# A two-branch graph network on one core: the last dense pairs in couples, and dense layer 1 in high and low parts beside the preparation

## The chip, the core and the metric

The kernel runs on one core of a Trainium2 chip. TensorE (PE), VectorE (DVE), ScalarE (ACT), GpSimd (POOL) and SyncE (SP, here only a queue of transfers) work side by side, each through its own list in order, and wait for each other by semaphores. The metric is the device time of one execution in microseconds (us); less is better.

## What is computed

```python
def reference(x, src, dst, edge_attr_2, ...):          # x: 50000 x 128, 12500 edges, dst sorted
    # first branch, Chebyshev layers
    h = tanh(layer(x, W1, b1))                          # 256 wide
    for _ in range(3): h = tanh(layer(h, W2, b2))
    x = layernorm(x + layer(h, W3, b3))
    # layer(h): hn = h * dinv; agg = segment_sum(hn[src], dst); [h, -(agg * dinv)] @ W + b
    # second branch, three GIN layers
    h = x
    for i in range(3):
        msg = relu(h[src] + edge_attr @ Wl[i] + bl[i])
        h = leaky((h + segment_sum(msg, dst)) @ W[i] + b[i])
    return layernorm(x + h)
```

At most 12500 of the 50000 nodes receive an edge. The kernel computes every node as if it received none (the dense work), computes the receiving nodes, one slot for each edge, properly (the sparse work), and overwrites the rows of those nodes in the output at the end.

## The kernel before

**Dense work.** The nodes are taken in 49 pairs (`PAIRS`) of blocks of 512 nodes, q = 0 and 1. `dense(k, l, q)` is layer l of 0 to 4 of the first branch, `gin(k, sub, q)` step sub of 0 to 4 of the second: turn in, three products with leaky ReLU, turn back and add. Each is one *slot*, ten slots make a pair, q alternates. A layer goes TensorE, ScalarE (tanh), and where it is *split* also a copy `high` rounded to fp32r on ScalarE (L1244) and the rest `low` on VectorE (L1653). A layer not split uses plain f32 products: two instructions of TensorE for each. `SPLIT_FIRST` names the split layers of the pairs below `FIRST` = 34, `SPLIT_LATER` those from there on; both are (2, 3). Layer 0 has its input split beforehand (`split_x`).

A gin step 1 to 3 goes TensorE (L1013), ScalarE (bias, L1257), VectorE (leaky ReLU, L1661), in place in one tile `y_t` and one PSUM bank for each q, so the next step of the same q waits for the one before. `norm1` and `norm2` are the layer norms of the two branches: statistics (L1587), 13 small chained instructions, then the scaling of eight 128x128 tiles on VectorE (L1615).

**Preparation.** Beside pairs 0 to 33 the tables of the edges are made: "runs" (VectorE, 25 chunks loaded by SP, pairs 2 to 5), "columns" at pair 6 (GpSimd: 100 indirect puts and 200 indirect gathers, L884 and L879), then 25 times "gather_x" (eight indirect gathers, from pair 20 on, one block for every 3.5 slots) and "store_x" twelve slots later. SP holds `load_x`, `load_y`, `store_y`, `store_out` and `store_x` (L724) in one list; `store_x(c)` waits for `gather_x(c)`.

**Sparse work.** 25 slot blocks (`BLOCKS`) in eight phases: L1 to L4 beside dense pairs 34 to 48, then L5, G1, G2, G3 beside the gin slots of pairs 20 (`EARLY`) to 48. A phase needs all rows of the one before in memory before its gathers start. A block's part has steps gather, in (turn, scan), mm, new, back, rows, and in L5 and G3 `norm_slots`, whose steps for two or four blocks run on VectorE and whose scaling (`scale_rows`, L1381) on ScalarE.

**The order.** `whole_plan` writes one list of pieces, and each engine carries out its own share of it in this order. `spread` deals the sparse parts among the slots by weights: `SLOTS` for a part with in, mm or back of a block, `GAP` for one without. The last 60 slots (`TAIL_SLOTS`, six pairs) have no sparse part. `with_norms` puts one step of each norm behind every piece, and puts all that is left at once where a load needs the buffer:

```python
        if what == "load_y" and pending("norm2", y_before(at[0])):
            put("norm2", None)
```

**The end.** GpSimd scatters `last_rows` into the output, 25 blocks of four indirect puts (L884), in order behind its last gather. Block b waits until the pairs whose rows it overwrites are stored (`pairs_due`), the last block for all 49 (`out_done`).

In G1, `come_in` on TensorE turns the slots' own rows into bank pb, `back` turns the chain's rows into the same bank (L1008), and ScalarE empties it (L1270, L1362).

## Time and profile before

| | us |
|---|---|
| median of three runs | 3108.41 (3106.94 to 3113.32) |
| the profiled execution | 3105.48 |
| its span, first to last instruction | 3103.7 |
| mean granted TensorE clock | 0.963 |

| share of the span | PE | PE weight load | DVE | ACT | POOL |
|---|---|---|---|---|---|
| busy | 91% | 59% | 64% | 61% | 44% |

A share is over the whole span, which has stages of different kinds. So the stages are what is to be read, each with its own bound, and in them what ended each wait. Matmuls are pipelined: their starts tell the rate, their lengths don't.

### The profile page before, as it was taken

To read this page: it belongs to the slowest core of one execution; us is meant where nothing else is said; L and a number is where in the kernel's file an instruction comes from. 1 tells how busy PE (TensorE), PEld (TensorE's weight loads), DVE (VectorE), ACT (ScalarE), POOL (GpSimd) and SP (SyncE) were. 2 spreads that over 40 slices of the span, in tenths; PEclk is the share of its full clock that TensorE was granted. 3 is DMA by queue.
4 is the path that set the end of the run, shared out by engine and by line. 5 is a ranking of instruction groups with operands and counts; after the bars stand their busy time and mean duration, and the time that the engine had idled before them with its cause. 6 is when DMAs were issued, how large, how long until landed. Compare 5 with 4: busy or idle time off the path is not lost. (4 is left out here: it accounts for less than half of the span.)

```text
span 3103.7 us, 37813 instructions
## 1 busy us (share of the span) xinstructions
PE 2814.2 (91%) x11458; PEld 1837.7 (59%) x11458; DVE 1986.5 (64%) x5289; ACT 1902.8 (61%) x3226; POOL 1371.6 (44%) x1339
## 2 busy tenths in 40 slices
PE   8789999999999999999999998999886988987664
PEld 5556666666666655578767776777443554543321
DVE  4777666676666733266656664565787657777765
ACT  5456666666666677667766766776555666765542
POOL 0006777777770000144324423341653554756584
PEclk9899999999999999999999999999998999998877
DMA  2232222235452265456646664665774777974432
GB/s 71 73 92 58 75 53 59 69 87 165 144 157 73 62 208 198 165 190 209 216 151 215 205 197 162 207 214 187 238 232 135 229 233 210 310 236 141 131 103 75
DMA packets 462534, 483.52 MB, mean 156 GB/s; under 512 B 45564, under 2 KB 378641, under 8 KB 462330
## 3 DMA queue, kind: packets, MB, share of 16 engines
q1 hardware_dynamic: 414332, 388.95, 40.3%
q0 software_dynamic: 48000, 92.14, 10.6%
q8 instruction: 94, 1.54, 0.2%
q14 instruction: 108, 0.88, 0.1%
HBM read 251.34 MB, written 229.80 MB: 155 GB/s over the span
## 5 line engine op out<-in xcount | busy, mean ns | idle before, releaser
L879 POOL DMA_INDIRECT got<-h_tab,h_idx x400 | 414.0, 1035 | 997.8 <-DMA h_tab<-new_rows 525.5
L1240 ACT ACTIVATE h_t<-mm,b_s 128x512 f32<-128x512 f32 x784 | 494.8, 683 | 430.8 <-PE mm L1013 429.5
L1013 PE MATMUL mm<-h_t,w_s 128*128 128x512 f32 x1176 | 532.9, 594 | 1.1 <-ACT h_t L1240 1.1
L1653 DVE TENSOR_TENSOR low<-h_t,high 128x1024 fp32r<-128x1024 f32 x196 | 238.9, 1219 | 366.6 <-ACT high L1244 366.4
L1013 PEld LDWEIGHTS mm<-h_t,w_s 128*128 128x128 f32 x1176 | 216.8, 192 | 225.3 <-issue 220.1
L1013 PE MATMUL mm<-high,w_hi 128*128 128x512 f32 (+1 forms) x784 | 344.8, 440 | 0.0
L1013 PE MATMUL mm<-high,w_lo 128*128 128x512 f32 (+1 forms) x784 | 310.3, 396 | 0.0
L1661 DVE SCALAR_TENSOR_TENSOR y_t<-y_t 128x512 f32<-128x512 f32 x294 | 201.8, 686 | 153.0 <-ACT y_t L1257 151.4
L879 POOL DMA_INDIRECT got<-g_tab,g_idx x200 | 216.7, 1083 | 166.3 <-DMA g_tab<-new_rows 66.5
L1013 PE MATMUL mm<-y_t,wg_s 128*128 128x512 f32 (+1 forms) x348 | 199.5, 676 | 89.3 <-DVE y_t L1661 75.2
L1681 DVE TENSOR_TENSOR_SCAN agg<-keep,agg,pa 128x512 f32<-128x512 bf16 x125 | 159.7, 1278 | 145.4 <-PE pb L1003 144.7
L1013 PE MATMUL mm<-low,w_hi 128*128 128x512 f32 (+1 forms) x784 | 215.6, 397 | 9.8 <-DVE low L1653 9.8
L884 POOL DMA_INDIRECT node_tab<-scatter_val,scatter_idx x100 | 105.2, 1052 | 254.4 <-DVE src_idx L1527 224.2
L1289 ACT ACTIVATE scaled<-got,coef 128x256 f32<-128x256 f32 (+1 forms) x500 | 202.0, 484 | 16.6 <-DMA got<-h_tab,h_idx 16.6
L1244 ACT ACTIVATE high<-h_t 128x1024 fp32r<-128x1024 f32 x196 | 207.2, 1057 | 6.2
L1311 ACT ACTIVATE agg_hi<-agg 128x1024 fp32r<-128x1024 f32 x75 | 79.5, 1060 | 171.7 <-DVE agg L1681 171.7
L1013 PEld LDWEIGHTS mm<-low,w_hi 128*128 128x128 f32 x784 | 147.7, 189 | 47.7 <-DVE low L1653 12.2
L1013 PEld LDWEIGHTS mm<-high,w_hi 128*128 128x128 f32 x784 | 148.4, 189 | 45.3 <-issue 16.3
L1013 PEld LDWEIGHTS mm<-high,w_lo 128*128 128x128 f32 x784 | 148.3, 189 | 44.8 <-issue 16.3
L1257 ACT ACTIVATE y_t<-mm,bg_s 128x512 f32<-128x512 f32 (+1 forms) x174 | 117.4, 677 | 72.4 <-PE mm L1013 71.5
L1693 DVE TENSOR_TENSOR state_lo<-state,state_hi 128x1024 fp32r<-128x1024 f32 x75 | 91.8, 1225 | 105.0 <-ACT state_hi L1303 105.0
L1013 PEld LDWEIGHTS mm<-y_t,wg_s 128*128 128x128 f32 x348 | 62.7, 210 | 156.9 <-DVE y_t L1661 116.8
(231 smaller groups left out, 6414.8 us busy)
## 6 DMA issues: line engine op xcount, KB each, us to landing
state_x<-new SPq DMA_DIRECT2D x100, 512.0 KB, 5.1
h_tab<-new_rows SPq DMA_DIRECT2D x100, 512.0 KB, 6.0
state<-state_x SPq DMA_DIRECT2D x100, 512.0 KB, 4.3
g_tab<-new_rows SPq DMA_DIRECT2D x100, 256.0 KB, 4.2
x_t<-in_x_turned SPq DMA_DIRECT2D x97, 256.0 KB, 4.3
y_in<-y_tab SPq DMA_DIRECT2D x69, 256.0 KB, 4.3
out_x<-y_in SPq DMA_DIRECT2D x69, 256.0 KB, 2.8
y_tab<-z_rows SPq DMA_DIRECT2D x65, 256.0 KB, 3.1
```

The costliest lines, as they stand in the source:

```text
L879: pool.indirect_dma_start(out=to, out_offset=None, in_=table, in_offset=bass.IndirectOffsetOnAxis(ap=index, axis=0)).then_inc(done, 16)
L884: pool.indirect_dma_start(out=table, in_=of, in_offset=None, out_offset=bass.IndirectOffsetOnAxis(ap=index, axis=0)).then_inc(done, 16)
L1013: last = pe.matmul(to[:, 0:cols], w, m, start=begin and i == 0, stop=end and i == len(weights) - 1)
L1240: last = act.activation(h_t[q][:, i, 0:c], mm[q][i][:, 0:c], ACT.Tanh, bias=bias[:, i:i + 1])
L1244: last = act.activation(high[q][:, :, 0:c], h_t[q][:, :, 0:c], ACT.Copy)
L1257: act.activation(y_t[q][:, 0:c], bank[:, 0:c], ACT.Identity, bias=bg_s[:, sub - 1:sub]).then_inc(u_ready, 1)
L1289: last = act.activation(scaled[q][:, j, 0:width], got[q][:, j, 0:width], ACT.Copy, scale=coef[:, t:t + 1])
L1311: act.activation(agg_hi[q][:, :, :], agg[q][:, :, :], ACT.Copy).then_inc(agg_high, 1)
L1653: dve.tensor_tensor(out=low[q][:, :, 0:c], in0=h_t[q][:, :, 0:c], in1=high[q][:, :, 0:c].bitcast(f32), op=ALU.subtract).then_inc(h_low, 1)
L1661: dve.scalar_tensor_tensor(out=y_t[q][:, 0:c], in0=y_t[q][:, 0:c], scalar=SLOPE, in1=y_t[q][:, 0:c], op0=ALU.mult, op1=ALU.max).then_inc(g ...
L1681: last = dve.tensor_tensor_scan(agg[q][:, i, :], keep[:, SB * b:SB * (b + 1)], msg[q] if ph in GIN else bank[:, :], agg[1 - q][:, i, SB - ...
L1693: dve.tensor_tensor(out=state_lo[q][:, :, :], in0=state[q][:, :, :], in1=state_hi[q][:, :, :].bitcast(f32), op=ALU.subtract).then_inc(stat ...
```

## The change

Dense layer 1 is split too in the pairs below 34. From pair 35 on (`COUPLED`), pairs go in couples: twenty slots, in which step sub of the two pairs follow each other, the second pair with its own tile (`z_t`) and its own PSUM bank (`mm[q][1]`). `norm2` of a couple is one chain of small instructions over both pairs, and from pair 20 on its scaling is done by ScalarE (`scale_out`). L5, G1 and G2 are dealt over the slots of pairs 20 to 34, G3 over the couples. The parts of the last two blocks of a phase get weights of their own (`DRAINED`). In G1 the own rows are turned into bank `mm[0][1]`, TensorE's wait for `chain_rows_ready` and `back`'s wait for `copied` go, and ScalarE empties the own and chain banks before the messages.

```diff
-SPLIT_FIRST, SPLIT_LATER = (2, 3), (2, 3)
+SPLIT_FIRST, SPLIT_LATER = (1, 2, 3), (2, 3)
+COUPLED = PAIRS - 14
+DRAINED = {L1: 0.5, L2: 0.5, L3: 0.5, L4: 0.5, L5: 0.1, G1: 0.1, G2: 0.1, G3: 0.4}
+DRAIN = 2
...
+def couple_slot(k, at):
+    sub, at = divmod(at, 4)
+    out = [("gin", k + at // 2, sub, at % 2)]
+    if (sub, at) == (0, 0):
+        out.append(("norm2", k - 1 if k == COUPLED else k - 2))
+    if sub == 3 and at in (0, 2) and k + 2 < PAIRS:
+        out.append(("load_y", k + 2 + at // 2))
+    if (sub, at) == (4, 3) and k + 2 == PAIRS:
+        out.append(("norm2", k))
+    return out
...
-            yield [p for p in part if 0 <= p[2] < BLOCKS], (SLOTS if inside else GAP)[ph]
+            drain = any(p[0] == "back" and p[2] >= BLOCKS - DRAIN for p in part) or not any(
+                p[0] in ("in", "mm", "back") and p[2] < BLOCKS - DRAIN for p in part)
+            yield [p for p in part if 0 <= p[2] < BLOCKS], (GAP if not inside else DRAINED if drain else SLOTS)[ph]
...
-    slots = [(gin_slot(k, at), []) for k in range(EARLY, PAIRS) for at in range(10)]
-    plan += spread(sparse_parts((L5, *GIN)), slots[:-TAIL_SLOTS])
+    plan += spread(sparse_parts((L5, G1, G2)), [(gin_slot(k, at), []) for k in range(EARLY, COUPLED) for at in range(10)])
+    slots = [(couple_slot(k, at), []) for k in range(COUPLED, PAIRS, 2) for at in range(20)]
+    plan += spread(sparse_parts((G3,)), slots[:-TAIL_SLOTS])
...
+        second = lambda k: k != together(k)[0]
+        gin_bank = lambda k, q: (pc, pd)[q] if k < EARLY else mm[q][1 if second(k) else 0]
+        y_tile = lambda k, q: z_t[q] if second(k) else y_t[q]
+        cb, ob = mm[1][1], mm[0][1]
...
@@ tensor, back
-                    pe.wait_ge(copied, BLOCKS + (min(b + 3, BLOCKS) if ph == G1 else BLOCKS))
+                    pe.wait_ge(scanned, number(G1, 0))
@@ tensor, come_in
-                        wait(pe, chain_rows_ready, b - 2)
-                        turn(pb, own[q], ST, SR)
                         if b == 0:
                             pe.wait_ge(z_evac, 2 * PAIRS)
+                        turn(ob, own[q], ST, SR)
@@ scalar, come_in
-                if ph in GIN:
-                    act.wait_ge(turned, n + 1)
-                    act.wait_ge(scanned, n - 1)
-                    act.activation(msg[q], pa[:, :], ACT.Relu).then_inc(msg_done, 1)
...
                 if ph == G1:
                     act.wait_ge(chain_turned, b + 1)
+                    wait(act, mm_done, 2 * (n - 1))
+                    act.activation(res[q][:, :], ob[:, :], ACT.Copy).then_inc(copied, 1)
                     wait(act, chain_mm, b - 1)
                     act.activation(chain_in[q], cb[:, :], ACT.Copy).then_inc(chain_copied, 1)
+                if ph in GIN:
+                    act.wait_ge(turned, n + 1)
+                    act.wait_ge(scanned, n - 1)
+                    act.activation(msg[q], pa[:, :], ACT.Relu).then_inc(msg_done, 1)
@@ scalar
+            def scale_out(k, q):
+                _, tiles, rows = dense_blocks(k)[q]
+                act.wait_ge(z2_scales, norm_number(k) - EARLY + 1)
+                tile = y_in[q][y_place(k)[0]]
+                for j in range(tiles):
+                    c = (2 * together(k).index(k) + q) * DT + j
+                    last = act.activation(tile[:rows, j, :], tile[:rows, j, :], ACT.Identity,
+                                          bias=d_shift[:rows, c:c + 1], scale=d_rstd[1][:rows, c:c + 1])
+                last.then_inc(ln2_done, 1)
@@ vector, norm2
+                if i == 4 and k >= EARLY:
+                    dve.wait_ge(ln2_done, 2 * k)
...
+                if k >= EARLY:
+                    c = slice(0, len(mine) * DT)
+                    dve.scalar_tensor_tensor(out=d_shift[:, c], in0=d_mean[1][:, c], scalar=-1.0, in1=d_rstd[1][:, c],
+                                             op0=ALU.mult, op1=ALU.mult).then_inc(z2_scales, 1)
+                    return
```

## Rows read from the trace of the kernel before

**Rows 1.** Windows: busy us of PE, PEld, DVE, ACT, POOL (instructions), then clock
```profile
0.00:220.00 220.00, 180.75 (x612) 114.64 (x612) 143.08 (x340) 103.92 (x153) 2.95 (x15) 0.94 0.28 78
...
250.00:1085.00 835.00, 827.97 (x3067) 534.22 (x3066) 562.85 (x1916) 513.81 (x768) 519.46 (x497) 1.00 0.34 92
...
2185.00:2353.00 168.00, 138.22 (x541) 78.10 (x541) 141.98 (x435) 93.75 (x215) 86.73 (x91) 0.96 0.76 228
...
2396.00:2579.00 183.00, 163.86 (x743) 95.62 (x742) 107.91 (x251) 121.25 (x221) 92.15 (x87) 0.98 0.73 219
...
2775.00:2932.00 157.00, 114.29 (x375) 57.70 (x374) 118.69 (x387) 81.58 (x160) 91.08 (x88) 0.86 0.47 138
...
2985.00:3076.00 91.00, 56.84 (x158) 23.99 (x158) 65.21 (x252) 38.67 (x68) 61.02 (x71) 0.85 0.28 87
```

**Rows 2.** Timeline of TensorE beside the preparation: start us, length us
```profile
606.78 0.39 PE L1013 MATMUL mm<-x_lo,w_hi 128*128 128x512 f32 x1
607.01 0.39 PE L1013 MATMUL mm<-x_hi,w_hi 128*128 128x512 f32 x1
...
610.82 7.03 PE L1013 MATMUL mm<-h_t,w_s 128*128 128x512 f32 x16
```

**Rows 3.** Groups, 250 to 1085 us: count, busy us, mean ns, idle before
```profile
L1653 DVE TENSOR_TENSOR low<-h_t,high 128x1024 fp32r<-128x1024 f32 x112 | 137.2, 1225 | 209.3 <-ACT high L1244 209.2
...
L1244 ACT ACTIVATE high<-h_t 128x1024 fp32r<-128x1024 f32 x112 | 118.7, 1060 | 3.5
...
L1648 DVE SCALAR_TENSOR_TENSOR z_t<-mm,b_s,x_t 128x512 f32<-128x512 f32 x57 | 42.6, 748 | 16.9 <-PE mm L1013 16.4
```

**Rows 4.** Timeline of GpSimd beside the preparation, first and last transfers
```profile
244.39 1.85 POOL L884 DMA_INDIRECT node_tab<-scatter_val,scatter_idx  x1 [224.18 <-DVE src_idx L1527]
...
925.71 1.14 POOL L879 DMA_INDIRECT new_rows<-in_x,x_dst_idx  x1 [0.30 <-issue]
```

**Rows 5.** Waits of the SyncE queue, 600 to 1050 us: total, times, longest
```profile
SPq L724 <- DMA new_rows<-in_x,x_dst_idx: 172.7, 24, 12.5
```

**Rows 6.** Timeline of the SyncE queue around 906 us
```profile
906.13 0.37 SPq L724 DMA_DIRECT2D src_dst_x<-new_rows  x1
906.60 1.50 SPq L746 DMA_DIRECT2D y_in<-y_tab  x2
```

**Rows 7.** Timeline of TensorE around 910 us: in brackets the idle time before
```profile
910.80 0.65 PE L1003 MATMUL pc<-ident,y_in 128*128 128x128 f32 x4 [1.25 <-DMA y_in<-y_tab]
```

**Rows 8.** Waits, 60 to 220 us: who for whom, total us, times, longest us
```profile
DVE keep L1413 <- DMA new_rows<-dst_x: 36.6, 20, 6.6
```

**Rows 9.** Waits, 2396 to 2579 us, phase G1
```profile
PE pb L1003 <- ACT new_rows L1362: 17.0, 22, 1.5
```

**Rows 10.** Waits, 2579 to 2609 us, between G1 and G2
```profile
POOL got L879 <- DMA g_tab<-new_rows: 43.6, 1, 43.6
```

**Rows 11.** Timeline of phase G3 around 2851 us: scaling of four slot blocks
```profile
2850.76 6.26 ACT L1381 ACTIVATE last_rows<-last_rows,s_shift,d_rstd 128x128 f32<-128x128 f32 x16 [8.10 <-DVE s_shift L1640]
```

**Rows 12.** Groups, 2985 to 3076 us, the last six pairs
```profile
L1661 DVE SCALAR_TENSOR_TENSOR y_t<-y_t 128x512 f32<-128x512 f32 x33 | 22.8, 691 | 20.0 <-ACT y_t L1257 19.5
...
L1381 ACT ACTIVATE last_rows<-last_rows,s_shift,d_rstd 128x128 f32<-128x128 f32 x20 | 7.9, 479 | 12.8 <-DVE s_shift L1640 12.8
```

**Rows 13.** Timeline around 3050 us: scaling and statistics of pairs
```profile
3049.35 2.25 DVE L1615 TENSOR_SCALAR y_in<-y_in,d_mean,d_rstd 128x128 f32<-128x128 f32 x8
...
3051.52 1.63 DVE L1587 BATCH_NORM_STATS2 d_stats<-x_t 128x6 f32<-128x128 f32 x8
```

**Rows 14.** Timeline of GpSimd, last scatter
```profile
2936.18 1.00 POOL L884 DMA_INDIRECT out_x<-last_rows,scatter_idx  x1 [0.16 <-issue]
...
3060.39 0.96 POOL L884 DMA_INDIRECT out_x<-last_rows,scatter_idx  x1 [0.30 <-issue]
3082.03 0.18 POOL L975 TENSOR_TENSOR carrier<-carrier 1x1 f32<-1x1 f32 x1 [20.68 <-SPq L759]
...
3093.26 0.96 POOL L884 DMA_INDIRECT out_x<-last_rows,scatter_idx  x1 [0.31 <-issue]
```

More of the change, by code:

```diff
@@ L101, in gin_slot @@
     out = [("gin", k, at // 2, at % 2)]
-    if at == 9 and k + 1 in (EARLY, PAIRS):
+    if at == 9 and k + 1 == EARLY:
         out.append(("norm2", k))
@@ L161, in z_before, with together @@
     return k - 1 if k >= FIRST - 1 else k - 2 if k > 1 else None
+def together(k):
+    if k < COUPLED:
+        return [k]
+    k -= (k - COUPLED) % 2
+    return [k, k + 1]
 def y_before(k):
@@ L187, in begin @@
             k, = at
-            steps[what] = [(what, k, i) for i in range(NORM_STEPS + 2)]
+            pairs = together(k) if what == "norm2" else [k]
+            scaled = what == "norm2" and k >= EARLY
+            steps[what] = [(what, k, i) for i in range(NORM_STEPS + (1 if scaled else 2))]
+            steps[what] += [("scale_out", p, q) for p in pairs for q in range(2)] if scaled else []
             if what == "norm1":
@@ L191, in begin @@
             else:
-                steps[what] += ([("out_done", k - 1)] if k else []) + [("store_out", k)]
+                steps[what] += [("out_done", p) for p in (together(k - 1) if k else [])]
+                steps[what] += [("store_out", p) for p in pairs]
             return
@@ L592, in slot_rows, with linear_count, norm_number @@
             return table[base:base + EP, :].rearrange("(b j p) f -> b p j f", j=ST, p=SR)[b]
+        def linear_count(k, sub, q):
+            pairs = together(k)
+            return 6 * pairs[0] + 2 * len(pairs) * (sub - 1) + 2 * pairs.index(k) + q + 1
+        def norm_number(k):
+            return k if k < COUPLED else COUPLED + (k - COUPLED) // 2
         def split_layers(k):
@@ L1083, in gin @@
                 else:
-                    pe.wait_ge(g_ready, 6 * k + 2 * (sub - 2) + q + 1)
+                    pe.wait_ge(g_ready, linear_count(k, sub - 1, q))
                 if sub < 4:
-                    product(bank, [wg_s[:, sub - 1, :]], [y_t[q][:, 0:c]], c).then_inc(g_mm, 1)
+                    product(bank, [wg_s[:, sub - 1, :]], [y_tile(k, q)[:, 0:c]], c).then_inc(g_mm, 1)
                 else:
-                    turn_back(bank, y_t[q], tiles, rows).then_inc(z2_turned, 1)
+                    turn_back(bank, y_tile(k, q), tiles, rows).then_inc(z2_turned, 1)
             def mm_block(ph, b, i):
@@ L1606, in norm_dense @@
                     for q, _, _ in mine:
-                        dve.wait_ge(evacuated, 2 * k + q + 1)
+                        dve.wait_ge(z_evac, 2 * k + q + 1)
                 if i < NORM_STEPS:
-                    norm(v, k, i, mine, tile)
+                    norm(0, k, i, mine, lambda q: z_tile(k, q))
                     return
-                dve.wait_ge(norm_link[v], NORM_STEPS * (k + 1))
-                q, tiles, rows = mine[i - NORM_STEPS]
+                dve.wait_ge(norm_link[0], NORM_STEPS * (k + 1))
@@ new lines, in norm1, with norm2 @@
+                scale_rows(0, *mine[i - NORM_STEPS], z_tile(k, i - NORM_STEPS), ln1_done)
+            def norm2(k, i):
+                mine = [(p, *block) for p in together(k) for block in dense_blocks(p)]
+                tiles = [y_in[q][y_place(p)[0]] for p, q, _, _ in mine]
+                if i == 0:
+                    for p, q, _, _ in mine:
+                        dve.wait_ge(z2_ready, 2 * p + q + 1)
+                if i == 4 and k >= EARLY:
+                    dve.wait_ge(ln2_done, 2 * k)
+                if i < NORM_STEPS:
+                    norm(1, norm_number(k), i, [block[1:] for block in mine], lambda q: tiles[q])
+                    return
+                dve.wait_ge(norm_link[1], NORM_STEPS * (norm_number(k) + 1))
+                if k >= EARLY:
+                    c = slice(0, len(mine) * DT)
+                    dve.scalar_tensor_tensor(out=d_shift[:, c], in0=d_mean[1][:, c], scalar=-1.0, in1=d_rstd[1][:, c],
+                                             op0=ALU.mult, op1=ALU.mult).then_inc(z2_scales, 1)
+                    return
+                scale_rows(1, *mine[i - NORM_STEPS][1:], tiles[i - NORM_STEPS], ln2_done)
@@ L1613, in norm_dense, with scale_rows @@
+            def scale_rows(v, q, tiles, rows, tile, done):
                 for j in range(tiles):
                     c = q * DT + j
-                    last = dve.tensor_scalar(tile(q)[:rows, j, :], tile(q)[:rows, j, :],
-                                             d_mean[v][:rows, c:c + 1], d_rstd[v][:rows, c:c + 1],
-                                             ALU.subtract, ALU.mult)
+                    last = dve.tensor_scalar(tile[:rows, j, :], tile[:rows, j, :], d_mean[v][:rows, c:c + 1],
+                                             d_rstd[v][:rows, c:c + 1], ALU.subtract, ALU.mult)
```

43 lines of the change are left out of this document (21 added, 22 removed).

## The prediction

> **What bounds the kernel now.** First the windows by stage [rows 1]. Beside the preparation (250 to 1085 us) TensorE is busy 828 of 835 us at full clock: it looks like the bound. The 57 sums of layer 4, two to a pair, make 28.5 pairs in it, 29.3 us each [rows 3]. The first 220 us hold six pairs at 36.7 us, with TensorE busy 82% [rows 1]; there VectorE waited 36.6 us for chunks of `dst_x` [rows 8]. Late, TensorE falls to 73% in G3 and 62% in the last six pairs, at clock 0.86 and 0.85, and VectorE is busy 76% and 72% [rows 1].
>
> Next, who is late beside TensorE in the first stage. GpSimd's chain of 500 indirect transfers runs from 244.4 to 926.9 us, 1.37 us each, begun when the tables of "columns" were ready [rows 4]. SP waited 172.7 us in 24 waits for its gathers, inside `store_x` [rows 5], and behind one such store, at 906.1, stands a load of `y_in` issued at 906.6 [rows 6], for which TensorE waited 1.25 us before 910.8 [rows 7]. So at about pair 28 GpSimd's chain already reaches TensorE, through SP's queue. That is the row on which my sum turns.
>
> Last the end. GpSimd's scatter begins at 2936.2, right behind the last gather of G3, and runs through to 3061.4; then it waits 20.7 us for stored dense rows, and its last put starts at 3093.3 [rows 14]. So the end is set by the dense pairs, but only by some 20 us.
>
> **The change, part by part**, against the profiled execution's 3105.5 us.
>
> *Layer 1 split, pairs 0 to 33.* An f32 instruction takes 0.43 us of TensorE (sixteen within 7.03 us, less the 0.16 by which a recorded length of 0.39 runs over the next start), an fp32r one 0.23 (starts 606.78 and 607.01) [rows 2]. Per q eight f32 instructions (3.43 us) give way to twelve fp32r ones (2.78): 0.65 us less, 1.3 us a pair. By TensorE alone that is 28 x 1.3 = 36 us for pairs 6 to 33. Each pair also gets two copies on ScalarE of 1.06 us and two subtractions on VectorE of 1.22 [rows 3]: ScalarE goes from 514/835 = 62% to about 72%, VectorE from 67% to 79% of a 28 us pair. Under that and the strict order I take back half of the gain. But up to pair 28 GpSimd's chain, which does not get shorter, holds TensorE at the same `y_in` load [rows 4 to 7]: what is gained ahead of 910.8 us is waited away there. What is left is pairs 29 to 33, 5 x 0.7 = 4 us. Pairs 0 to 5 are not TensorE's [rows 8]; two more subtractions a pair go partly into VectorE's waits. Bounds -8 (TensorE's gain) and +15 us (12 x 1.22 exposed); I take 0, and since "columns" starts behind them, a shift there moves GpSimd's chain with it. Sum of this part **-4 us**, bounds -36 and +15.
>
> The Trainium skill, "FP8 and Floating Point Precision", TensorE Precision Notes, says that true FP32 takes four passes through the array. By that rule three products in place of one f32 product save a quarter, 0.86 us per q; the rows give 0.65, because an fp32r pass of three costs 0.23 and not 0.215. With the rule TensorE alone would gain 48 us instead of 36, and behind GpSimd's chain 1 us more than I take.
>
> *Scaling of `norm2` from VectorE to ScalarE, from pair 20.* VectorE loses eight tiles, 2.25 us a pair [rows 13]; ScalarE gains eight of 0.39 us (16 in 6.26) [rows 11], 3.1 us. In L5 VectorE is busy 142 of 168 us [rows 1], with some 2.4 pairs there: at most -5, I take **-3 us**. In G1 ScalarE goes from 66% to about 75%.
>
> *G1's banks.* TensorE waited 17.0 us in 22 waits for ScalarE to empty pb [rows 9]. The new bank takes this loop away. TensorE is busy 90% of the phase [rows 1], so most of it can be won; ScalarE's new work gives some back: **-10 us**, bounds -17 and 0. What is late next is TensorE itself.
>
> *Weights.* With G1 and G2 the weights of a phase's last parts fall by 6 x 0.5 = 3.0 of 66.6, in L5 by 1.6 of 34; a weight is worth 230/248.8 = 0.92 slots now and 150/159.6 = 0.94 after. The first three phases take 150 slots for 154.6. GpSimd waits 43.6 us for the last rows between G1 and G2 [rows 10]; some two slots of 1.4 us less in front of them, three times, are 8 us, and the 4.6 slots moved to the couples cost about 1 us each there: **-4 us**, bounds -10 and 0.
>
> *G3 in couples.* G3 has 80 slots instead of 75.4, up to its last gather about 64 instead of 59. Before, 157 us [rows 1]. VectorE loses 2.25 us a pair and half of the small steps, ScalarE gains 3.1. The stop where ScalarE waits 8.1 us for the norms of the slots and then scales for 6.3 [rows 11] stays. A slot's partner is now four slots back. I take **-8 us** for the time up to the last gather, bounds -25 and +10.
>
> *The last six pairs in three couples.* Now 91 us, 15 a pair, for 33 + 3 (shorter) leaky ReLUs; VectorE waits 20.0 us for ScalarE [rows 12]. VectorE is busy 65.2/6 = 10.9 us a pair [rows 1]: eight long operations of 0.69, statistics 1.63, scaling 2.25 [rows 12, 13], and 1.5 of small steps. In a couple half the small steps and no scaling are left, 7.9. ScalarE: (38.7 - 7.9 for slot rows)/6 = 5.1 [rows 1, 12], plus 3.1: 8.2. So 8.2 a pair is the floor and 15 the ceiling. But in a couple without sparse parts `load_y` at its twelfth slot finds `norm2` unfinished: 16 + 4 + 2 + 2 steps against one a slot. All the rest is put at once, four scalings in a row, 6.3 us of ScalarE. I take 11 a pair: 66 us, -25. The last norm, now over 15 tiles and scaled by ScalarE, is longer: before, from the end of this stretch, where the last sum falls, 28 us; after, 30.
>
> But GpSimd's scatter needs from its start to the last put of block 22 125.2 us, then two blocks, 10.5, and 9.5 to the end [rows 14]: with the last four gathers 149 us behind 2932, against 172 now. The dense way takes 51 + 66 + 30 = 147. Both end together, so of 172 us I take off **-23 us** at most and **-21** after their play; bounds -23 and -5.
>
> The Trainium skill, "SBUF - State Buffer", Who interferes with whom, says that a VectorE `tensor_scalar` can take the port pair that GpSimd shares, and that GpSimd's transfers then wait. Here puts take 0.96 to 1.0 us [rows 14] beside such scalings. With the rule the scatter would shorten by some 4 us, a third of one step of my sum.
>
> Sum: -4 - 3 - 10 - 4 - 8 - 21 = **-50 us**, 3055.5 for the profiled execution. It stands 2.9 us below the median of the runs shown; so the median goes to **3058 us**.
>
> **The rivals.**
> (a) *The split pays in full.* TensorE is busy 99% beside the preparation [rows 1]; that speaks for it, the wait at 910.8 [rows 7] against. -36 instead of -4: **3026 us**.
> (b) *ScalarE becomes the bound of the late phases.* It gets 3.1 us a pair in strict order, lumps of 6.3 us, and each now waits for VectorE's chain [rows 11]. G1 -5, weights 0, G3 +8, end -8, the rest -4 - 3: -12, **3096 us**. For it: ScalarE's waits of 8.1 us; against: it was busy 42% of the last 91 us [rows 1].
> (c) *VectorE's work slows GpSimd's chain beside the preparation.* 46 more subtractions stand beside it; at half of 1.22 us held for 75% of them, 21 us later: +17 instead of -4: **3079 us**. For it: GpSimd takes 1.37 us a transfer where 0.95 + 0.30 would be the least [rows 4, 14]; against: VectorE is busy 67% there already.
> (d) *Slower: the path from layer 0 to layer 1 comes open.* Behind layer 0 TensorE has only the other q's six instructions, 1.4 us, where the tanh is now followed by copy and subtraction, 2.28 us. Open in full for both q it costs 4.6 - 1.3 = 3.3 us in each of 34 pairs, +112, with -46 late: **3174 us**. It decides from 2.7 us open a pair on (46/34 + 1.3). Against: layers 2 and 3 do the same today and TensorE stays at 99% [rows 1].
>
> **How the numbers follow.** Forecast 0.50 (its own range 3038 to 3078), (a) 0.16, (b) 0.20, (c) 0.08, (d) 0.06. A measurement tells some 0.2%, 6 us, from no change. Faster: all of the forecast and (a), most of (b) and (c): 0.90; same 0.04, from (b); slower 0.06. The range takes in (a) and (b) with a few us around: 3018 to 3100; what is left out is (d) and the far ends of the bounds.
>
> **What would show it.** In the profile after: SP's waits for the gathers longer than 172.7 us, TensorE waiting for `y_in` or `x_t` around 750 to 910 us by some 15 us in all, and GpSimd's last gather of the preparation within 5 us of 927. In G1 no wait for L1362 and some 6.8 us a block. In the end GpSimd's gap before the last two blocks under 5 us instead of 20.7, and 11 us a pair. Wrong: a first stage that ends 20 us earlier or later than 1048 us, pairs of the couples at over 14 us, or a gap in the scatter of 15 us or more.

## The result, and the profile after

The changed kernel takes 3092.05 us (median of four runs, 3088.79 to 3096.19) against 3109.4 for the kernel before on the same chip: 0.9947 of it, with a 95% interval of 0.9935 to 0.9959. So it is faster by 17 us, inside the range, and a third of the 51 us forecast. The profiled execution took 3096.19 us with a span of 3094.1, against 3103.7 before.

Where the difference lies is seen when each phase is measured from its first scan on VectorE to the first scan of the next, in both traces; the last two rows meet at GpSimd's last gather. Each column is one execution. Four kernels whose program for the first stage is the same (the change, e7, e8, e10) ended it between 1094 and 1103 us, so a few us in that row can be the execution's own:

| stretch | before, us | after, us | difference | forecast |
|---|---|---|---|---|
| start to first scan of L1 | 1081.7 | 1103.4 | +22 | -4 |
| L1 | 241.6 | 241.0 | -1 | 0 |
| L2, L3, L4 | 861.7 | 849.6 | -12 | 0 |
| L5 | 210.7 | 213.7 | +3 | -3 |
| G1 | 213.8 | 196.1 | -18 | -10 |
| G2 | 165.5 | 172.8 | +7 | -4, with L5 and G1 (weights) |
| G3 to its last gather | 159.7 | 161.8 | +2 | -8 |
| scatter, last gather to last put | 158.6 | 145.3 | -13 | -21 |

They sum to -10 us, and the spans differ by 9.6. Three things stand out: the first stage is the largest miss; a gain of 12 us lies where the list of pieces is the same in both kernels; and G2 became longer.

**The first stage.** Windows of the changed kernel, columns as in [rows 1]:
```profile
250.00:1106.00 856.00, 795.09 (x3292) 579.66 (x3292) 623.99 (x1975) 566.46 (x824) 543.82 (x499) 0.96 0.33 90
2409.00:2578.00 169.00, 161.22 (x763) 98.70 (x764) 100.00 (x220) 136.72 (x264) 90.15 (x85) 1.00 0.81 243
2778.00:2935.00 157.00, 110.33 (x384) 59.84 (x383) 106.38 (x321) 92.25 (x192) 89.93 (x87) 0.85 0.46 134
2975.00:3061.00 86.00, 54.55 (x200) 31.69 (x198) 60.83 (x211) 52.78 (x107) 69.02 (x78) 0.82 0.30 99
```
Beside the preparation TensorE stands idle for 61 of 856 us, where it was busy 828 of 835. It had been faster up to there, as two rows of VectorE's timeline show, the sums of layer 4 of the first q in pairs 6 and 19:
```profile
253.47 0.75 DVE L1724 SCALAR_TENSOR_TENSOR z_t<-mm,b_s,x_t 128x512 f32<-128x512 f32 x1
...
617.80 0.75 DVE L1724 SCALAR_TENSOR_TENSOR z_t<-mm,b_s,x_t 128x512 f32<-128x512 f32 x1 [0.84 <-PE mm L1058]
```
Thirteen pairs in 364.3 us are 28.0 a pair. The same sums of the kernel before stand at 250.3 and 633.0: 29.4 a pair. So TensorE gained 1.4 us a pair, and was 15 us ahead at pair 19. Then it stops; waits of TensorE, of VectorE and of SP's queue, 600 to 1110 us (total, times, longest):
```profile
PE pc L1048 <- DMA y_in<-y_tab: 53.4, 5, 33.1
...
DVE x_hi L1620 <- DMA x_t<-in_x_turned: 19.7, 1, 19.7
```
```profile
SPq L769 <- DMA new_rows<-in_x,x_dst_idx: 235.7, 25, 32.0
```
And the timelines of SP's queue and TensorE around the longest of them:
```profile
731.07 0.37 SPq L769 DMA_DIRECT2D src_dst_x<-new_rows  x1
731.55 1.36 SPq L791 DMA_DIRECT2D y_in<-y_tab  x2
```
```profile
736.75 1.11 PE L1048 MATMUL pc<-ident,y_in 128*128 128x128 f32 x4 [33.14 <-DMA y_in<-y_tab]
```
It is the pair of rows on which the prediction turned [rows 6, 7], with 33.14 us of waiting in place of 1.25. SP's wait for the gathers grew from 172.7 [rows 5] to 235.7 us, all of it before 1050 us. But a lead that is waited away would bring the stage to its old end. It ended 22 us later, because GpSimd itself became slower. GpSimd in the changed kernel, first and last transfer of the preparation, and its busy time over the window of both:
```profile
247.56 1.85 POOL L929 DMA_INDIRECT node_tab<-scatter_val,scatter_idx  x1 [227.32 <-DVE src_idx L1587]
...
950.76 0.94 POOL L924 DMA_INDIRECT new_rows<-in_x,x_dst_idx  x1 [0.30 <-issue]
```
```profile
245.00:960.00 715.00, 545.95 (x500) 0.96 0.35 95
```
The kernel before, same window (the clock after the count is TensorE's):
```profile
245.00:960.00 715.00, 523.54 (x500) 1.00 0.36 97
```
The same 500 transfers take 22.4 us longer, the chain begins 3.2 us later, and it ends at 951.7 instead of 926.9 us [rows 4].

**G1.** TensorE is busy 161 of 169 us, at full clock, and its wait for L1362 [rows 9] is gone. The wait of VectorE's scans for ScalarE is not. It is the largest of the phase in the change, 2407 to 2600 us, and as long in total as in the kernel before, 2400 to 2590 us, with a longer longest one:
```profile
DVE agg L1758 <- ACT scaled L1323: 46.1, 24, 4.8
```
```profile
DVE agg L1681 <- ACT scaled L1266: 46.7, 23, 3.0
```
One place in VectorE's timeline in the change, and what ScalarE does there:
```profile
2451.45 1.28 DVE L1758 TENSOR_TENSOR_SCAN agg<-keep,agg,scaled 128x512 f32<-128x512 bf16 x1 [4.76 <-ACT scaled L1323]
```
```profile
2445.86 1.63 ACT L1420 ACTIVATE y_in<-y_in,d_shift,d_rstd 128x128 f32<-128x128 f32 x4
...
2448.35 1.63 ACT L1420 ACTIVATE y_in<-y_in,d_shift,d_rstd 128x128 f32<-128x128 f32 x4
```
L1323 makes the messages for the scans. In this block the two halves of a scaling, 1.63 us each, stand ahead of the message, and the scan waits 4.76 us.

**The end.** The last sums of the dense pairs, and GpSimd's last scatter:
```profile
2985.19 0.68 DVE L1743 TENSOR_TENSOR x_t<-mm,x_t 128x512 f32<-128x512 f32 x1
...
3059.76 1.15 DVE L1743 TENSOR_TENSOR y_in<-mm,y_in 128x512 f32<-128x512 f32 x2
```
```profile
3065.52 0.96 POOL L929 DMA_INDIRECT out_x<-last_rows,scatter_idx  x1 [0.31 <-issue]
3074.49 0.18 POOL L1020 TENSOR_TENSOR carrier<-carrier 1x1 f32<-1x1 f32 x1 [8.01 <-SPq L804]
...
3083.69 0.96 POOL L929 DMA_INDIRECT out_x<-last_rows,scatter_idx  x1 [0.31 <-issue]
```
The last sum of a couple starts at 2985.19, and that of the third couple after it at 3060.4 (the second of the two in its row): 75 us for six pairs, 12.5 each, 11 forecast, 15 before. GpSimd still waits 8.0 us for the stored rows of the last pairs, 20.7 before [rows 14].

### The profile page after: what moved, and what is told of

Same layout as the page of the kernel before. It is cut to its first block and busy times, and to the rows that moved or that the text cites. A ratio compares the mean times of both kernels' runs of the same rounds, so it can differ in the third digit from the quotient of the medians.

```text
span 3094.1 us, 38382 instructions
## 1 busy us (share of the span) xinstructions
PE 2746.9 (89%) x11730; PEld 1900.1 (61%) x11730; DVE 1991.0 (64%) x5036; ACT 2048.2 (66%) x3525; POOL 1393.4 (45%) x1339
## 5 line engine op out<-in xcount | busy, mean ns | idle before, releaser
L1729 DVE TENSOR_TENSOR low<-h_t,high 128x1024 fp32r<-128x1024 f32 x264 | 322.1, 1221 | 333.9 <-ACT high L1291 333.3
L1058 PE MATMUL mm<-high,w_hi 128*128 128x512 f32 (+1 forms) x1056 | 453.5, 430 | 1.6 <-ACT high L1291 1.6
L1058 PE MATMUL mm<-high,w_lo 128*128 128x512 f32 (+1 forms) x1056 | 416.2, 394 | 0.0
L1058 PE MATMUL mm<-low,w_hi 128*128 128x512 f32 (+1 forms) x1056 | 287.6, 395 | 14.3 <-DVE low L1729 14.3
L1058 PE MATMUL mm<-h_t,w_s 128*128 128x512 f32 (+1 forms) x632 | 289.7, 594 | 0.0
L1291 ACT ACTIVATE high<-h_t 128x1024 fp32r<-128x1024 f32 x264 | 279.5, 1059 | 8.4
L1758 DVE TENSOR_TENSOR_SCAN agg<-keep,agg,pa 128x512 f32<-128x512 bf16 x125 | 159.7, 1277 | 138.7 <-PE pb L1048 138.6
L1058 PEld LDWEIGHTS mm<-low,w_hi 128*128 128x128 f32 x1056 | 198.9, 190 | 61.4 <-DVE low L1729 19.7
L1058 PEld LDWEIGHTS mm<-h_t,w_s 128*128 128x128 f32 x632 | 116.0, 192 | 113.1 <-issue 107.9
L1058 PE MATMUL mm<-y_t,wg_s 128*128 128x512 f32 x264 | 146.4, 655 | 30.0 <-DVE y_t L1738 15.3
L1758 DVE TENSOR_TENSOR_SCAN agg<-keep,agg,scaled 128x512 f32<-128x512 bf16 x75 | 96.2, 1283 | 86.0 <-ACT scaled L1323 85.5
L924 POOL DMA_INDIRECT got<-y_tab,y_idx x100 | 105.9, 1059 | 91.3 <-DMA y_tab<-new_rows 36.8
```

Of the source, the lines that this page charges most:

```text
L924: pool.indirect_dma_start(out=to, out_offset=None, in_=table, in_offset=bass.IndirectOffsetOnAxis(ap=index, axis=0)).then_inc(done, 16)
L1058: last = pe.matmul(to[:, 0:cols], w, m, start=begin and i == 0, stop=end and i == len(weights) - 1)
L1291: last = act.activation(high[q][:, :, 0:c], h_t[q][:, :, 0:c], ACT.Copy)
L1729: dve.tensor_tensor(out=low[q][:, :, 0:c], in0=h_t[q][:, :, 0:c], in1=high[q][:, :, 0:c].bitcast(f32), op=ALU.subtract).then_inc(h_low, 1)
L1758: last = dve.tensor_tensor_scan(agg[q][:, i, :], keep[:, SB * b:SB * (b + 1)], msg[q] if ph in GIN else bank[:, :], agg[1 - q][:, i, SB - ...
```

## The experiments

Ratios are to the kernel before on the same chip, with the 95% interval; "one" marks a single execution.

| | what | us | ratio |
|---|---|---|---|
| e1 | before + split | 3128.68 | 1.0066 (1.0043 to 1.0089) |
| e2 | change without split | 3077.24 | 0.9897 (0.9872 to 0.9921) |
| e3 | change, gathers spaced | 3048.35 | 0.9805 (0.9781 to 0.983) |
| e4 | before + G1's banks | 3087.87 | 0.9932 (0.9907 to 0.9957) |
| e5 | before + wider tiles | 3094.34 | 0.9956 (0.9941 to 0.9971) |
| e6 | before + subtractions | 3142.7 | one |
| e7 | change without couples | 3108.01 | 1.0007 (0.9998 to 1.0017) |
| e8 | change, scaling on VectorE | 3061.41 | 0.9848 (0.9824 to 0.9872) |
| e9 | e3 and e8 together | 3021.02 | 0.9718 (0.9693 to 0.9743) |
| e10 | change without `DRAINED` | 3087.65 | 0.9934 (0.9911 to 0.9956) |
| e11 | before, gathers spaced | 3104.07 | 0.999 (0.9979 to 1.0002) |
| e12 | e9 without couples, `DRAINED` | 3043.67 | 0.9798 (0.9773 to 0.9822) |
| e13 | before + statistics | 3109.82 | one |
| e14 | before + copies | 3106.73 | one |
| e15 | before + 512 bytes | 3108.28 | 0.9997 (0.9986 to 1.0008) |
| e16 | before + 32 bytes | 3108.96 | 1.0008 (0.9998 to 1.0019) |
| e17, e18 | before + 96, 352 bytes | 3096.59, 3101.78 | one each, beside one of before at 3112.94 |

### The split of layer 1

```diff
 e1: the kernel before           e2: the changed kernel, the other way round
-SPLIT_FIRST, SPLIT_LATER = (2, 3), (2, 3)
+SPLIT_FIRST, SPLIT_LATER = (1, 2, 3), (2, 3)
...
```
With it goes TensorE's wait for the split weights, which stands in layer 1 where that is split and in layer 2 otherwise.

> The kernel before with dense layer 1 split in pairs 0 to 33 and nothing else. Theory (GpSimd's chain is the bound beside the preparation, through SP's queue, and gets some 22 us longer): the sum of layer 4 of pair 33 falls at about 1070 us as in the changed kernel, the wait of TensorE for y_in is some 30 us near pair 22, and the time is 12 to 22 us above the kernel before. Rival (ScalarE and VectorE are the bound): TensorE's loss is spread over all pairs as waits for high and low, pairs 6 to 19 are not faster than 29.5 us each. Rival two (the loss comes from another part of the change): no slower than before, 0 to -30 us.

> The changed kernel with layer 1 not split beside the preparation. Theory: pair 33 ends at 1048 us again and the time falls by 12 to 22 us, to some 3072 us; the late phases save 31 us at most. Rival (the split pays somewhere): no faster than the changed kernel.

Alone the split makes the kernel 20 us slower: the first scan of L1 comes at 1100 us, against 1082, and TensorE waits 42.3 us for `y_in` (28.4 in one piece), where the kernel before waits 1.3. Without it the changed kernel has that scan at 1080 us, and takes 15 us less. So the split is the part that loses, and it loses in both surroundings. GpSimd's 500 transfers take 542.6 us with it alone and 522.8 us (499 of them in the window) without it. What holds TensorE is GpSimd's chain, and e3 gives it room in the list:

```diff
-        ... divmod(10 * PREP_X + 7 * b // 2, 10) ... ("gather_x", b)
-        ... divmod(10 * PREP_X + 7 * b // 2 + 12, 10) ... ("store_x", b)
+        ... divmod(10 * PREP_X + 4 * b, 10) ... ("gather_x", b)
+        ... divmod(10 * PREP_X + 4 * b + 18, 10) ... ("store_x", b)
```


> The changed kernel with the gathers of x put every 4 slots instead of 3.5 and each store of them 18 slots behind instead of 12, so that SP does not stand at a gather that GpSimd has not finished. Theory: TensorE keeps 28.1 us a pair up to pair 33, which ends at about 1012 us instead of 1070, and the time falls by 45 to 58 us, to about 3040. Rival (ScalarE and VectorE bind once GpSimd doesn't): pair 33 ends at 1040 us or later, and less than 30 us are won. If GpSimd's chain itself then ends past 1010 us, phase L1 starts late and takes part of it back.

> The kernel before with the spacing of the gathers of x alone. Theory (there SP's queue only just reaches TensorE, one wait of 1.3 us): within 6 us of the kernel before. Rival (SP's waits already cost time spread over the stage): 10 us or more faster.

With a block every 4 slots instead of 3.5, and its store 18 slots behind instead of 12, the change's first scan falls to 1054 us, and the kernel gains 44 us. That is a little less than was expected: the last sum of pair 33 falls at 1021 us, not 1012. The two numbers of the edit were not tried apart. TensorE's waits for a transfer in 250 to 1056 us are then:
```profile
PE pc L1048 <- DMA y_in<-y_tab: 8.0, 1, 8.0
```
GpSimd is no faster (its last gather starts at 954.5 us). The arithmetic: the changed kernel goes through a slot in 2.80 us, so its list asks for eight gathers every 9.8 us, while GpSimd at 704 us for 500 needs 11.3 for eight. Four slots are 11.2. In the kernel before, where a slot lasts 2.94 us, the list asked for eight in 10.3 us and GpSimd needed 10.9: nearly in step. That fits e11, where the same edit does nothing that can be told (1077 us for the first scan, ratio 0.999).

### What slows GpSimd

```diff
 e6 (VectorE, layer 0, pairs 0 to 33)
+ for i in range(2):
+     dve.tensor_tensor(out=agg_lo[q][:, i, 0:c], in0=x_t[q][k % 2][:, 0:c],
+                       in1=x_hi[q][:, 0:c].bitcast(f32), op=ALU.subtract)
 e13 (VectorE, same place)
+ for i in range(6):
+     dve.bn_stats(probe[:, q, i, :], x_t[q][k % 2][:, 0:128])
 e14 (ScalarE, layer 0, pairs 0 to 33)
+ for i in range(2):
+     act.activation(agg_lo[q][:, i, 0:c], x_t[q][k % 2][:, 0:c], ACT.Copy)
```


> The kernel before with two more subtractions of 128x512 on VectorE for every block of pairs 0 to 33, of tiles in SBUF and into a tile that nothing reads; TensorE and ScalarE do nothing more. Theory (VectorE's work slows GpSimd's transfers): GpSimd's chain takes some 700 us instead of 682 and its 500 transfers are busy 540 us or more instead of 524. Rival (ScalarE's copies or TensorE's pace do it): 524 us again.

> The kernel before, with six extra statistics of a 128x128 piece of x_t per block in pairs 0 to 33 on VectorE (one input in SBUF each, some 0.2 us, into a tile that nothing reads; about 1.2 us a block, as much as e6 added with subtractions of two SBUF inputs). If any work of VectorE slows GpSimd's indirect transfers: their 500 take about 548 us again between 245 and 960 us, not 523.5, and the first stage ends some 20 us later. If only instructions with two inputs in SBUF (or such that write 2 KB a partition) do it: 523 to 528 us and the stage ends within 8 us of before.

> The kernel before, with two extra copies x_t to agg_lo (128x512, some 0.6 us) per block in pairs 0 to 33 on ScalarE (nothing reads the result). If it is VectorE's subtractions alone that slow GpSimd: 523 to 528 us of transfers. If any traffic in SBUF beside it does (ScalarE's new copies too): 535 us or more, and then e1's and the change's added time is to be shared between the copies and the subtractions.

GpSimd's busy time, 245 to 960 us, first of e6, then e13, then e14:
```profile
245.00:960.00 715.00, 548.61 (x500) 0.98 0.35 94
```
```profile
245.00:960.00 715.00, 528.06 (x500) 1.00 0.36 97
```
```profile
245.00:960.00 715.00, 523.23 (x500) 1.00 0.36 97
```
And what was added in that window, e6, e13 and e14 (count, busy us, mean ns):
```profile
L1653 DVE TENSOR_TENSOR agg_lo<-x_t,x_hi 128x512 fp32r<-128x512 f32 x92 | 59.1, 682 | 0.0
```
```profile
L1654 DVE BATCH_NORM_STATS2 probe<-x_t 128x6 f32<-128x128 f32 x288 | 59.9, 277 | 0.0
```
```profile
L1243 ACT ACTIVATE agg_lo<-x_t 128x512 fp32r<-128x512 f32 x96 | 55.7, 642 | 0.0
```
The three additions are of nearly equal length. 59 us of subtractions lengthen the transfers by 25.1 us; 60 us of statistics by 4.5; 56 us of ScalarE's copies not at all. In nine traces in which VectorE and ScalarE have the work of the kernel before in this stage, the count lies between 517.9 and 525.4 us. So neither VectorE's being busy nor ScalarE's traffic makes the difference; the kind of VectorE's instruction does. The change adds subtractions of the kind of e6, the `low` of layer 1. The 46 of them that the prediction set beside the chain, at 1.225 us [rows 3], are 56 us, and 22.4 us were measured.

e6 also shows the way from there to TensorE without any change of TensorE's own work. Its pace up to pair 19 is that of the kernel before, 29.4 us a pair. Then it waits, 600 to 1110 us:
```profile
PE pc L1003 <- DMA y_in<-y_tab: 26.4, 3, 13.3
```
The first scan of L1 comes at 1111 us, against 1082; in e13, with as much added work on VectorE, it comes at 1087.

The traces show it transfer by transfer as well. GpSimd and VectorE in the kernel before:
```profile
445.33 0.94 POOL L879 DMA_INDIRECT of_src<-node_tab,src_idx  x1 [0.30 <-issue]
446.58 1.92 POOL L879 DMA_INDIRECT of_dst<-node_tab,dst_idx  x1 [0.30 <-issue]
```
```profile
446.44 1.22 DVE L1653 TENSOR_TENSOR low<-h_t,high 128x1024 fp32r<-128x1024 f32 x1
```
The first transfer meets no subtraction and takes 0.94 us. The second begins 0.14 us into one, and ends 0.84 us after the subtraction has ended. The same, counted in that trace over the transfers that begin while a VectorE instruction has more than 0.13 us left:

| VectorE's instruction (kernel before) | its large inputs | transfers | mean, us |
|---|---|---|---|
| `low` | two in SBUF | 74 | 1.46 |
| leaky ReLU of `y_t` | two in SBUF | 24 | 1.15 |
| `x_lo` | two in SBUF | 16 | 1.07 |
| conversion to `x_hi` | one in SBUF | 24 | 1.07 |
| sum `z_t` | one in PSUM, one in SBUF | 22 | 0.95 |
| statistics | one in SBUF | 38 | 0.95 |
| none at all during the transfer | | 82 | 0.95 |

73 of the 74 transfers under `low` end 0.81 to 0.88 us after it, most often 0.82: they stand until the subtraction has ended. The means of the blocking kinds differ with the length of the instruction, 1.22 us for `low` and about 0.7 for the two below it. In e6, 41 transfers that begin under an added subtraction take 1.42 us; in e13, 40 under added statistics take 0.95, so its 4.5 us do not come from these. The writing of the result is not the cause either: the sum `z_t` writes 128x512 numbers to SBUF as the subtraction of e6 does, and holds nothing up. Nor is it two inputs alone, since the conversion has one. Between the kernel before and the change, what the transfers took beyond 0.946 us each grew by 19.7 us for those that ran mostly beside `low` (122 of them before, 172 after), out of 22.4.

The Trainium skill, "SBUF — State Buffer", Who interferes with whom, says that a VectorE instruction with two inputs in SBUF contends with a GpSimd instruction that reads SBUF, and that one with a single input contends only in the modes that take both ports, which `cast` can enter. If an indirect transfer is taken as an instruction that reads SBUF, the traces agree with both: 1.46 us under `low`, 1.07 under the conversion, 0.95 under the statistics. The same section tells of a probe in which `tensor_tensor` did not stall DMA; here it does, and the measurement decides. What within an indirect transfer it is that waits, no run here shows.

### The parts of the late phases

```diff
 e4: the kernel before; also the two moves in ScalarE's come_in that the change's diff shows
-                    pe.wait_ge(copied, BLOCKS + (min(b + 3, BLOCKS) if ph == G1 else BLOCKS))
+                    pe.wait_ge(scanned, number(G1, 0))
...
-                        wait(pe, chain_rows_ready, b - 2)
-                        turn(pb, own[q], ST, SR)
+                        turn(ob, own[q], ST, SR)
```


> The kernel before with the banks and the order of phase G1 alone. Theory: G1 with the gap behind it takes 196 us instead of 213, as in the changed kernel, and the time falls by 12 to 17 us. Rival (the weights of the drained parts and the fewer slots did it): G1 stays above 208 us and the time moves by less than 6 us.

G1's banks alone are worth 21 us. G1 lasts 186.4 us instead of 213.8, and TensorE is busy 158.2 of 160 us: so it now bounds the phase, and more came back than the 17.0 us of waiting for L1362 [rows 9]. The scans' wait for ScalarE, 46.7 us before, is 25.9 us here; whether that comes from the bank or from the two moves on ScalarE was not tried apart. In the change G1 lasts 196.1. The next run tells where the ten went.

```diff
 e8: the changed kernel
-            scaled = what == "norm2" and k >= EARLY
+            scaled = False
...
-                if k >= EARLY:
-                    ... d_shift ... .then_inc(z2_scales, 1)
-                    return
-                scale_rows(1, *mine[i - NORM_STEPS][1:], tiles[i - NORM_STEPS], ln2_done)
+                _, _, tiles_, rows_ = mine[i - NORM_STEPS]
+                scale_rows(1, i - NORM_STEPS, tiles_, rows_, tiles[i - NORM_STEPS], ln2_done)
```


> The changed kernel with the scaling of norm2 back on VectorE from pair 20 on. Theory (ScalarE's eight tiles a pair take back what the bank of G1 won): G1 with the gap takes 186 us instead of 196 as in the kernel with the banks alone, G2 some 4 us less, and the whole is 5 to 15 us faster than the changed kernel, less what the last couples lose to VectorE. Rival (VectorE's relief was worth it): slower by 5 us or more.

With the scaling back on VectorE the changed kernel takes 31 us less, where 5 to 15 were expected. G1 falls to 186.6 us, as in e4, G2 from 172.8 to 162.9, and the scatter from 145.3 to 141.7. The wait of the scans in G1, read as above:
```profile
DVE agg L1751 <- ACT scaled L1323: 29.6, 22, 2.7
```
So the step that I took for -3 us costs 25 us by the profiled executions and 31 by the medians: ScalarE's strict order puts 3.3 us of scaling a pair in front of messages for which VectorE's scans, and behind them the whole chain of a sparse block, are waiting. VectorE had the time free: in G1 of the change it is busy 100 of 169 us.

```diff
 e7: the changed kernel
-COUPLED = PAIRS - 14
+COUPLED = PAIRS            # and the plan of before: L5 to G3 over pairs 20 to 48, all but TAIL_SLOTS
```


> The changed kernel without the couples: L5 to G3 dealt over the slots of pairs 20 to 48 one by one as before, all other parts of the change kept. Theory (the couples save the wait at the end and cost a little in G3): from the last gather to the end 167 us again instead of 156, the whole 5 to 15 us slower than the changed kernel. Rival (the couples win nothing, since GpSimd's scatter follows close behind): within 4 us.

Without couples the changed kernel is as slow as the kernel before: they bring 16 us by the medians, 19 by the ratios. The scatter takes 162.2 us instead of 145.3, and G1 and G2 differ by +6 and -3. In the profiled executions the first stage, whose program is the same, was 9 us shorter here.

```diff
 e10: the changed kernel
-            yield [...], (GAP if not inside else DRAINED if drain else SLOTS)[ph]
+            yield [...], (GAP if not inside else SLOTS)[ph]
```


> The changed kernel with the weights of a phase's last parts as before (no DRAINED). Theory: L5 and G2 to the next phase 2 to 4 us longer each, the whole 0 to 8 us slower. Rival (the filler only moves elsewhere and costs the same there): within 3 us.

The weights do nothing that can be told: 3087.65 against 3092.05 us, with intervals that overlap (0.9911 to 0.9956 and 0.9935 to 0.9959).

### The version that beats both

> The changed kernel with the scaling of norm2 back on VectorE and the gathers of x spaced by 4 slots with their stores 18 slots behind. Theory (the two costs are independent: one in the first stage, one in G1 and later): -44 us from the spacing and -31 from the scaling, 3017 us, faster than both kernels. Rival (they share a bound further on): above 3035 us.

> The kernel before with the split of layer 1, the spacing, the wider tiles and the bank of G1; no couples, no scaling on ScalarE, no weights of drained parts. Theory (single effects add up: tiles -12, bank -20, split with the spacing -36 less what GpSimd's longer chain costs): 3040 us, plus or minus 6. Against the kernel with all of it, 3017 us, this gives the couples' worth when VectorE scales: some 20 us. Rival (the couples are worth nothing then): within 6 us of that kernel.

e9 is e8 with e3's spacing: 3021.02 us, 2.8% below the kernel before. The two gains add up (44 + 31 = 75 expected of 3092, 71 measured). e12 takes the couples and `DRAINED` out of it, and costs 23 us more. That may be more than the 16 to 19 us of e7, as it would be if ScalarE held the couples up there, but the intervals do not part the two. GpSimd's last puts in e9:
```profile
2995.86 0.96 POOL L929 DMA_INDIRECT out_x<-last_rows,scatter_idx  x1 [0.30 <-issue]
2998.42 0.18 POOL L1020 TENSOR_TENSOR carrier<-carrier 1x1 f32<-1x1 f32 x1 [1.59 <-SPq L804]
```
The gap of 20.7 us has shrunk to 1.6: but for these the end is now set by GpSimd's scatter. Early it is again TensorE, busy 791 of 806 us.

### The gain in L2 to L4

```diff
 e5: the kernel before
-        widths = (2 * DT, 2 * DT, GROUP[G3] * ST)
+        widths = (2 * DT, 4 * DT, GROUP[G3] * ST)
+        d_shift = sb("d_shift", [P, 4 * DT])
 e15 to e18: the kernel before, ahead of the tile "got"; 128, 8, 24, 88 numbers
+        pad = sb("pad", [P, 128])
```


> The kernel before with the change's wider norm tiles and its extra small tile (nothing is computed in them), so that the tiles behind them lie at the changed kernel's offsets: no instruction differs. Seen so far: in every kernel with these tiles the fp32r products of phases L2 to L4 start 227 ns apart, in every one without them 234, and the three phases together are 11 us shorter. Theory (where the tiles lie sets the rate of the fp32r products): 227 ns here too, L2 to L4 11 us shorter, GpSimd's chain beside the preparation unchanged, 3090 to 3100 us. Rival (something else of the change does it): 234 ns and no difference from the kernel before.

> The kernel before, with an unused tile of 512 bytes a partition behind the tiles of the norms, so that all tiles behind it lie 512 bytes further. The wider tiles of the change moved them by 352 bytes, and fp32r instructions of TensorE then started every 227 ns instead of 234. If the place modulo 512 bytes decides: still 234 ns and the time of before, 1.000 (0.997 to 1.002). If any move away from the old place does: 227 ns and about 0.996.

> The same with an unused tile of 32 bytes. If the place within 64 bytes decides (352 is 5.5 times 64): 227 ns and about 0.996, as in e5. If it takes a larger offset: 234 ns and 1.000.

> The kernel before with an unused tile of 96 bytes a partition in the same place. 352 is 96 more than 256. If the place modulo 128 or 256 bytes decides: fp32r instructions of TensorE start every 227 ns, as in e5. If not: 234 ns, as with 32 and 512 bytes.

> The kernel before with an unused tile of 352 bytes a partition in the same place: every tile behind it lies exactly where the wider tiles of the change put it. If the place of those tiles is the cause of e5's gain: 227 ns and some 3095 us. If it is something else in e5: 234 ns.

In e5 no instruction differs from the kernel before, only where tiles lie: those behind the tiles of the norms are 352 bytes further on. It gains 12 us, 10 of them in L2 to L4, as the change does. TensorE's timeline in L2, eight starts of fp32r products from the first row to the beginning of the last, in the kernel before:
```profile
1624.65 0.40 PE L1013 MATMUL mm<-high,w_hi 128*128 128x512 f32 x1
...
1626.53 1.09 PE L1013 MATMUL mm<-low,w_hi 128*128 128x512 f32 x4
```
The same in e17, with 96 bytes:
```profile
1618.78 0.39 PE L1014 MATMUL mm<-high,w_hi 128*128 128x512 f32 x1
...
1620.60 1.07 PE L1014 MATMUL mm<-low,w_hi 128*128 128x512 f32 x4
```
And in e16, with 32 bytes:
```profile
1623.02 0.40 PE L1014 MATMUL mm<-high,w_hi 128*128 128x512 f32 x1
...
1624.88 1.09 PE L1014 MATMUL mm<-low,w_hi 128*128 128x512 f32 x4
```
1.88, 1.82 and 1.86 us, or 235, 228 and 233 ns a start. Over L1 to L4 the median distance of such starts, by tile, is 234 or 235 ns in the kernel before and with 512 bytes, 233 to 235 with 32, and 227 for most tiles (232 at most among the fp32r products that follow each other) with 96, with 352 and in e5. So it is the place of the tiles, and a move by 96 bytes does what one by 352 does, while 512 or 32 do next to nothing. Which of the tiles it is, and why, stays open. L2 to L4 take 861.7 us in the kernel before, 862.2 with 512 bytes and 851.1 with 352. The whole time with 352 bytes, 3101.78 us in one execution, is above the 3095 that was expected.

## Why the prediction missed

The measured time lies inside the stated range, but only a third of the forecast gain came, and two terms of the sum had the wrong sign: the split of layer 1 and the scaling on ScalarE. One of the prediction's own signs of being wrong came about as well: the last sums of the first stage fell at 1070 us, 22 after 1048.

**What bounds.** Read rightly: TensorE ahead, GpSimd's chain just behind it, touching it through SP's queue at one load of `y_in`, and the end set by the dense pairs by 20 us. The place at which the first stage would be decided was named, and it was decided there.

**The split, -4 us, measured +15 (e2) to +20 (e1), in the first stage alone +18 to +23.** TensorE's gain was sized well: 1.3 us a pair from rows, 1.1 in e1 (254 to 623 us in its trace for 13 pairs, 28.4 each) and 1.4 in the change, where the tiles' new places help. By the four passes of the Trainium skill, "FP8 and Floating Point Precision", TensorE Precision Notes, the estimate was 1.7 a pair; the traces stay with the rows. Two statements failed. First, "under that and the strict order I take back half of the gain": nothing was taken back; ScalarE and VectorE had room. Second, and this made the sign wrong, the chain "does not get shorter", so that no more than the lead is waited away: its length was taken as unchanged. It got longer, by 22.4 us of transfers, and began 3.2 us later where 0 was taken. The cause is that of rival (c), priced at 21 us later and given a chance of 0.08, on the argument that VectorE was busy 67% there already. What e13 and the single transfers show is that the share of busy time is the wrong measure: the kind of instruction decides, and the change adds just the kind that counts. The last five pairs gave some of it back: the chain ends 25 us later, the stage 22. TensorE waited 53.4 us for `y_in`, where the prediction expected some 15.

**The scaling, -3 us, measured +25 to +31.** This was the second step that failed. VectorE's eight tiles in L5 were not on any path that set the end; ScalarE's were, from G1 on. The figure of 75% busy in G1 was written down (measured 137/169 = 81%) and nothing was drawn from it. It is the mechanism of rival (b), which gave 3096 us and so lies close to the 3092 measured. But it came there by other terms: its -5 for G1 was -18, its +8 for G3 +2, its -8 for the end -13, and it held the first stage at -4. The time agreeing is chance, and without the room given to this rival the range would have ended at 3078.

**G1's banks, -10 us, measured -21 alone.** The mechanism was right. The size was cut for "ScalarE's new work", which is what hit it in the change (-18), and capped by one wait of 17.0 us, while in e4 TensorE came to be busy 99% of the phase.

**The weights, -4 us.** Nothing that can be measured (e10).

**G3 in couples, -8 us, and the end, -21.** Measured together: 16 to 19 us by e7, and 23 where the scaling stays on VectorE (e9 against e12), against 29. Up to the last gather of G3 nothing was gained (159.7 and 161.8 us); all of it is in the scatter. There six pairs took 75 us and not 66; a scaling of 6.3 us stands in one couple between its steps on ScalarE, as foreseen. The 30 us from the last sum to the end were 33.7 (3094.1 less 3060.4). "Under 5 us" was expected of the gap, 8.0 was found. The 4 us that the rule on scalings in the Trainium skill, "SBUF — State Buffer", Who interferes with whom, would have taken off the scatter did not come: from its first put to the end of the last one before the gap GpSimd needed 125.2 us before, and 126.8 after (2939.7 to 3066.5). In the kernel before only nine of the 100 puts began under such a scaling with more than 0.13 us left, and took 0.98 us on average where 0.96 is usual, so there was little to win.

**Rival (a)** gave 3026 us for a split that pays in full. It does, for the most part, once the list leaves room for GpSimd: e3 has its first stage 28 us earlier than before, against the 36 that TensorE alone would have allowed. **Rival (d)** did not occur: TensorE's pace shows no open path between layers 0 and 1.

**Not in the forecast at all** were the 12 us in L2 to L4, from the places of tiles. Less those, some 5 of the 17 us gained are left for all that the prediction had summed to 50.

## What to carry to other kernels

When work is added to one engine, look at whom it slows, not only at how busy that engine is: here 56 us more of VectorE's subtractions made GpSimd's transfers 22 us longer, and through one in-order queue TensorE lost all that the edit had brought. When an engine is made faster, divide what its list asks of the slowest helper by its new pace (eight gathers in 9.8 us against 11.3 needed), and space the requests before judging the edit: the same split cost 20 us, and with the requests spaced brought the first stage 28 forward. And work should not be moved onto an engine which feeds a serial chain in strict order (3.3 us a pair of scaling in front of the messages cost 25 to 31 us) merely because the other engine is the busier one.

## What the runs showed of the hardware

Two things were not expected. Moving SBUF tiles by 96 or 352 bytes, with no instruction changed, took fp32r matmuls of 512 columns from a start every 234 ns to one every 227, and the kernel's time down by 0.4%; 32 and 512 bytes did not; plain f32 ones kept their 429 ns in all of these. And an indirect transfer of GpSimd that begins under certain instructions of VectorE stands until these have ended, and ends 0.82 us later: 1.46 us on average under a 128x1024 subtraction of two SBUF tiles, against 0.95 without it. Other operations with two inputs in SBUF and a conversion with one do the same; statistics with one, and sums with one input in PSUM, do not. Over the chain that is 25.1 us for 59 us of added subtractions, 4.5 for 60 us of statistics (which lengthen no transfer that begins under them), and 0 for 56 us of ScalarE's copies.
